# A two-layer graph attention kernel: the first layer's aggregation with the roles of features and masks exchanged

## The chip, the cores and the metric

The kernel runs on one core of a Trainium2 chip. The metric is the device time in microseconds (us). A core has five engines that run their own instruction streams and wait for one another through semaphores: TensorE (PE; its weight loads are shown as PEld), VectorE (DVE), ScalarE (ACT), GpSimd (POOL) and SyncE (SP), which here issues most DMAs.

## The reference

There are 4096 nodes with 128 features each, and a 4096 x 4096 int32 adjacency matrix that is symmetric, has ones on its diagonal and under one per cent ones elsewhere. Two attention layers follow one another, each with a residual and a layer norm.

```
H = x @ W_fc + b_fc;  s = H @ w_att[:128];  d = H @ w_att[128:]
x = layernorm(x + softmax(where(adj > 0, s_i + d_j + b_att, -1e9), over j) @ H)

h = x @ W;  e = leaky_relu(h @ a[:128] (of i) + h @ a[128:] (of j), slope 0.01)
x = layernorm(x + elu(softmax(where(adj > 0, e, -1e12), over j) @ h))
```

In the first layer the term of row i cancels in the softmax, so row i of the result is the sum of exp(d_j) H_j over the neighbours j, divided by the sum of exp(d_j): a product of the 0/1 mask with a matrix that is the same for all rows. The second layer has a weight for each pair (i, j).

## The kernel before

Rows of `x` are held as 32 tiles of 128. `layer_one` has three stages that overlap.

**Preparation.** In eight groups of four tiles, PE turns `x` (`turn_x`) and multiplies it with the weights (`h_ps`, L474), DVE adds constants to the logits (`logits`, L300 and L305), ACT takes the exponential (L214), and DVE weighs the features with it (L335). ACT, POOL and DVE split the float32 result into three bf16 parts (L218, L170, L222, L311). `h_ps` has two buffers, so the product of one group runs while another is weighed.

**Masks.** SP loads the adjacency in 128 pieces of 512 KB, each with 1024 columns of a row tile, into a ring of four pieces (three more tiles go early into parts of `store` that are not yet needed). DVE turns a piece into bytes of 0 or 64 (`convert`, L293), PE transposes 128 x 128 blocks of byte pairs as bf16 (`turn_mask`, L428, 16 a tile), and ACT copies the 2048 byte pairs of a tile from PSUM twice: to `stage` for this layer (L228) and to `store` for the second layer (L232). A byte of 64 is the number 2 in fp8, and the factor cancels in the softmax.

**Aggregation and finish.** For each row tile PE runs 32 matmuls (`aggregate`, L441). In each, 128 x 128 bytes of `stage` are the stationary operand (every second byte of a block), and 387 columns move: three bf16 parts of 128 features and the weight. DVE then sums the three parts (L363), divides, adds the residual, takes the layer norm (with POOL for the root, L183 and L185) and forms three dot products for the second layer (L386, L389), a tile at a time. Both run in a loop over pairs of tiles, and the finish of one tile runs beside the aggregation of the next. The last tile's finish lies in `layer_two` (`finish_first_layer`), beside the second layer's first work.

`layer_two` first spreads the rows' logits over the partitions with 32 float32 matmuls (`spread_sources`, L923), takes exponentials, and then runs over all j: ACT (L682) and DVE (L827) make 128 x 4096 weights from logits and `store`, and PE aggregates with float32 matmuls of 512 columns (L933; each is two records). Between the layers all engines meet at the end of the first layer's block. Each engine executes its stream in order; a wait on one instruction holds back everything behind it on that engine.

Of the kernel before, what the change touches and what calls it, by code (L numbers as in the profile page):

```python
# [15 lines left out]
P = 128  # L16
N = 4096
D = 128
TILES = N // P
PAIRS = TILES // 2  # L20
EARLY = 3
CHUNKS = 4
CW = N // CHUNKS
PARTS = 3
GROUP = 4
GROUPS = TILES // GROUP
SUMS_BANK = 5
# [15 lines left out]
def layer_one(nc, keep, x_rows, adj_rows, w_fc, b_fc, w_att, b_att, w_gat, a_gat):  # L43

    store, x_sb, sd1, lsum, sd0, w_out, ident, avec, banks = (keep[n] for n in (
        "store", "x_sb", "sd1", "lsum", "sd0", "w_out", "ident", "avec", "banks"))  # L50
    with ExitStack() as ctx:
        sb = lambda name, shape, dt: ctx.enter_context(nc.sbuf_tensor(name, shape, dt))
        sem = lambda name: ctx.enter_context(nc.semaphore(name))
        parts = sb("parts", [P, TILES, PARTS, D + 1], BF16)
        adj_sb = sb("adj_sb", [P, CHUNKS, CW], I32)
        mask8 = sb("mask8", [P, 2, N], U8)
        stage = sb("stage", [P, 2, N], U8)
        ident16 = sb("ident16", [P, P], BF16)
        w1sd = sb("w1sd", [P, 2], F32)
        bias_row = sb("bias_row", [P, D], F32)  # L60
        dconst = sb("dconst", [P, 2], F32)
        b_att_sb = sb("b_att_sb", [P, 1], F32)
        e_in = sb("e_in", [P, 2, GROUP], F32)
        eps = sb("eps", [P, 1], F32)
        minus_half = sb("minus_half", [P, 1], F32)
        sums = sb("sums", [P, D + 1], F32)
        linv = sb("linv", [P, 1], F32)
        held_l = sb("held_l", [P, 1], F32)
        y = sb("y", [P, D], F32)
        stats = sb("stats", [P, 6], F32)  # L70
        mv = sb("mv", [P, 2], F32)
        var = sb("var", [P, 1], F32)
        rstd = sb("rstd", [P, 1], F32)
        prod = sb("prod", [P, 3, D], F32)


        def late(tile, at, shape):
# [5 lines left out]


        early = [store[:, 8 + 4 * n:12 + 4 * n, :].rearrange("p t c -> p (t c)").bitcast(I32).rearrange(
            "p (a c) -> p a c", a=CHUNKS) for n in range(EARLY)]

        xT = [late(TILES - 1 - n, 0, [GROUP * P]) for n in range(2)]
        g32 = [late(TILES - 3 - n, 0, [GROUP, D + 1]) for n in range(3)]
        last_rep, att_row, gat_row = late(TILES - 6, 0, [P]), late(TILES - 6, 128, [2, D]), late(TILES - 6, 384, [2, D])  # L90
        w0, w1 = late(TILES - 7, 0, [D + 2]), late(TILES - 7, 256, [D])
        w_prod, w_prod1 = late(TILES - 7, 384, [2, D]), late(TILES - 7, 640, [2, D])

# [3 lines left out]
        acc = banks[:, SUMS_BANK - 1:SUMS_BANK + 1, :]  # L97
        hps = banks[:, 6:8, :]

        h_banks = [hps, turned[:, 1, :, :].rearrange("p q l -> p (q l)").bitcast(F32).rearrange("p (a c) -> p a c", a=2)]  # L100
        h_ps = [x[:, :, 0:2 * (D + 2)].rearrange("p a (b c) -> p a b c", b=2) for x in h_banks]

        spare = turned[:, 0, :, :].rearrange("p q l -> p (q l)").bitcast(F32)
        avec_ps, last_ps = spare[:, 0:256], spare[:, 256:384]
# [3 lines left out]
        adj_landed = [sem(f"adj_landed{c}") for c in range(CHUNKS)]  # L108
        early_landed = [[sem(f"early{n}_landed{c}") for c in range(CHUNKS)] for n in range(EARLY)]
        ident_ready, ident16_ready, consts_ready = sem("ident_ready"), sem("ident16_ready"), sem("consts_ready")  # L110
        pool_step = sem("pool_step")
        bias_added = sem("bias_added")
        w0_ready, w1sd_ready, w_made = sem("w0_ready"), sem("w1sd_ready"), sem("w_made")
        prep_step = sem("prep_step")
        x_turned, xT_ready, h_ready, e_in_ready, e_ready = (sem(n) for n in (
            "x_turned", "xT_ready", "h_ready", "e_in_ready", "e_ready"))
        g_ready, hi_ready, rest_ready, mid_ready, parts_ready = (sem(n) for n in (
            "g_ready", "hi_ready", "rest_ready", "mid_ready", "parts_ready"))
        chunk_done, mask_turned, staged, stored, sums_ready = (sem(n) for n in (
            "chunk_done", "mask_turned", "staged", "stored", "sums_ready"))  # L120
        acc_drained, tile_step, var_ready, var_step, rstd_ready, w_read = (sem(n) for n in (
            "acc_drained", "tile_step", "var_ready", "var_step", "rstd_ready", "w_read"))
        STEPS = 6
# [4 lines left out]

        block = ctx.enter_context(nc.Block())

        @block.sync
        def _(sp):
            load_x(sp, 0)
            sp.wait_ge(w_landed, 16 * 4)
            load_x(sp, 2)
            load_x(sp, 3)

            def load(q, b, landing=None, landed=adj_landed, wait=None):

                for c in range(CHUNKS):  # L140
                    if wait is not None:
                        sp.wait_ge(chunk_done, wait + c)
                    sp.dma_start((adj_sb if landing is None else landing)[:, c, :],
                                 adj_rows[q, b, :, c * CW:(c + 1) * CW]).then_inc(landed[c], 16)

            load(0, 0)
            load(0, 1, early[0], early_landed[0])
            load(1, 0, early[1], early_landed[1])
            load(1, 1, early[2], early_landed[2])
            load(2, 0, wait=1)  # L150
            load(2, 1, wait=CHUNKS * 4 + 1)
            with sp.Fori(3, PAIRS) as q:
                for b in range(2):
                    load(q, b, wait=CHUNKS * (2 * q + b - 1) + 1)

        @block.gpsimd
        def _(pool):
            nc.gpsimd.memset(ident[:, :], 0.0).then_inc(pool_step, 1)
            pool.wait_ge(pool_step, 1)
            nc.gpsimd.affine_select(out=ident[:, :], in_=ident[:, :], compare_op=ALU.not_equal, fill=1.0,  # L160
                                    base=0, pattern=[[-1, P]], channel_multiplier=1).then_inc(ident_ready, 1)
            pool.wait_ge(ident_ready, 1)
            nc.gpsimd.tensor_copy(ident16[:, :], ident[:, :]).then_inc(ident16_ready, 1)
            nc.gpsimd.memset(eps[:, :], EPS).then_inc(consts_ready, 1)
            nc.gpsimd.memset(avec[:, 2, :], 1.0 / D).then_inc(consts_ready, 1)
            nc.gpsimd.memset(minus_half[:, :], -0.5).then_inc(consts_ready, 1)
            for g in range(GROUPS):

                pool.wait_ge(hi_ready, g + 1)
                nc.gpsimd.tensor_tensor(g32[g % 3], g32[g % 3], parts[:, GROUP * g:GROUP * (g + 1), 0, :],  # L170
                                        ALU.subtract).then_inc(rest_ready, 1)

            pool.wait_ge(w_landed, 16 * 4)
            pool.wait_ge(x_turned, GROUPS)
            for g in range(GROUPS):
                xg = x_sb[:, GROUP * g:GROUP * (g + 1), :]
                nc.gpsimd.tensor_tensor(xg, xg, bias_row[:, :].rearrange("p (o d) -> p o d", o=1).to_broadcast(
                    [P, GROUP, D]), ALU.add).then_inc(bias_added, 1)

            def root(t):  # L180

                pool.wait_ge(var_ready, t + 1)
                nc.gpsimd.tensor_tensor(var[:, :], mv[:, 1:2], eps[:, :], ALU.add).then_inc(var_step, 1)  # L183
                pool.wait_ge(var_step, t + 1)
                nc.gpsimd.tensor_tensor(rstd[:, :], var[:, :], minus_half[:, :], ALU.pow).then_inc(rstd_ready, 1)  # L185

            with pool.Fori(0, TILES - 1) as t:
                root(t)

        @block.scalar  # L190
        def _(act):
            act.dma_start(w0[:, 0:D], w_fc).then_inc(w_landed, 16)
            act.dma_start(att_row.rearrange("p s d -> p (s d)"),
                          w_att.rearrange("(o d) -> o d", o=1).to_broadcast([P, 2 * D])).then_inc(w_landed, 16)
            act.dma_start(bias_row[:, :], b_fc.rearrange("(o d) -> o d", o=1).to_broadcast([P, D])
                          ).then_inc(w_landed, 16)
            act.dma_start(b_att_sb[:, :], b_att.to_broadcast([P, 1])).then_inc(w_landed, 16)
            load_x(act, 1)
            act.dma_start(w1, w_gat).then_inc(w1_landed, 16)
            act.dma_start(gat_row.rearrange("p s d -> p (s d)"), a_gat.rearrange("d o -> o d").to_broadcast([P, 2 * D])  # L200
                          ).then_inc(w1_landed, 16)

            def turn_out(g):

# [5 lines left out]
            def exp_logits(g):  # L210
                act.wait_ge(e_in_ready, g + 1)
                if g >= 3:
                    act.wait_ge(parts_ready, g - 2)
                nc.scalar.activation(g32[g % 3][:, :, D], e_in[:, g % 2, :], ACT.Exp).then_inc(e_ready, 1)  # L214

            def first_part(g):
                act.wait_ge(g_ready, g + 1)
                nc.scalar.copy(parts[:, GROUP * g:GROUP * (g + 1), 0, :], g32[g % 3]).then_inc(hi_ready, 1)  # L218
# [1022 lines left out]
```

## Time and profile before

| what | us |
|---|---|
| median of 3 runs (lowest to highest) | 505.25 (502.66 to 507.2) |
| profiled execution, first to last instruction (span) | 502.4 |
| PE busy, share of the span | 457.5, 91% |
| DVE busy, share of the span | 376.1, 75% |
| ACT busy, share of the span | 319.1, 64% |

No device time of its own is listed for the profiled execution beside its span; the three runs lie from 0.3 to 4.8 us above that span. The span counts from the first to the last instruction of the profiled execution. An engine is busy while one of its instructions executes; waiting and issuing DMAs is not counted. Matmuls are pipelined: the mean duration of one is longer than the distance between two, so the distance is read from a row that holds many in a line.

### The profile page before, as it was taken

The numbers are of one execution on the slowest core, as the hardware profiler recorded it, in microseconds if no ns is written. First come the engines' busy times: TensorE is split into PE (matmuls) and PEld (weight loads), VectorE is DVE, ScalarE is ACT, GpSimd is POOL, SyncE is SP. The second block draws the span as 40 slices with busy tenths as digits, with TensorE's granted clock in tenths as the row PEclk, the third lists the DMA queues.
The fourth block names the chain that finished last, engine by engine and source line by source line (L and its number), as shares of the span: only waits on it lengthen the run. The fifth ranks groups of instructions, "written<-read, shape, count | busy, mean of one in ns | idle before, by whom it ended". The sixth has DMA issues, their size and how long they took to land.

```text
span 502.4 us, 7635 instructions
## 1 busy us (share of the span) xinstructions
PE 457.5 (91%) x2280; PEld 255.3 (51%) x2280; DVE 376.1 (75%) x724; ACT 319.1 (64%) x344; POOL 124.0 (25%) x180
## 2 busy tenths in 40 slices
PE   5747999999999999999999999999999999999940
PEld 4624666666666666666744444444444444443430
DVE  2889888887888887888687776666666788888653
ACT  2574555555555555554597777788877777665551
POOL 0367111111111111111110000000000477779412
PEclk9997999999999999999999999999999999999995
DMA  7990599999998999891000000000000000000002
GB/s 206 405 407 23 173 335 333 334 333 326 321 322 317 332 335 338 305 337 72 0 3 0 0 0 0 0 0 0 0 0 0 0 21 22 21 22 23 0 0 65
DMA packets 23599, 71.95 MB, mean 143 GB/s; under 512 B 2464, under 2 KB 7200, under 8 KB 23584
## 3 DMA queue, kind: packets, MB, share of 16 engines
q1 hardware_dynamic: 22192, 70.79, 39.2%
q10 hardware_dynamic: 1392, 0.98, 0.8%
q8 instruction: 7, 0.11, 0.1%
q14 instruction: 8, 0.07, 0.0%
HBM read 69.67 MB, written 2.10 MB: 143 GB/s over the span
## 4 chain that ended last, share of the span: by engine, by line
PE 33%; DVE 7%; ACT 6%; POOL 4%; issue 0%; ACTq 0%; DVEq 0%
PE banks L933 32%; DVE ring L827 4%; ACT ring L682 2%; POOL y L614 2%; ACT y L712 2%; ACT ring L715 1%; DVE stats L862 1%; DVE y L848 1%; PE banks L923 1%; DVE mv L865 1%; POOL rstd L608 0%; POOL feats L622 0%; ACT y L759 0%; POOL feats L624 0%; PE banks L968 0%
## 5 line engine op out<-in xcount | busy, mean ns | idle before, releaser
L933 PE MATMUL banks<-ring,feats 128*128 128x512 f32 x512 | 223.5, 594 | 3.3 <-DVE ring L827 2.8
L827 DVE SCALAR_TENSOR_TENSOR ring<-ring,store 128x1536 f32<-128x1536 f32 x96 | 151.1, 1579 | 53.1 <-ACT ring L682 52.1
L441 PE MATMUL banks<-parts,stage 128*128 128x387 bf16 x1024 | 177.6, 331 | 1.5 <-ACT stage L228 1.5
L682 ACT ACTIVATE ring<-grow,minus,fac 128x1536 f32<-128x1536 f32 x96 | 145.7, 1528 | 44.0 <-PE banks L933 43.6
L933 PEld LDWEIGHTS banks<-ring,feats 128*128 128x128 f32 x512 | 95.8, 190 | 125.9 <-issue 115.0
L441 PEld LDWEIGHTS banks<-parts,stage 128*128 128x128 fp8e4 x1024 | 99.6, 99 | 68.8 <-issue 2.1
L228 ACT COPY stage<-banks 128x2048 uint16<-128x2048 uint16 x32 | 59.7, 1865 | 85.9 <-PE banks L428 85.9
L293 DVE TENSOR_SCALAR mask<-adj_sb 128x1024 uint8<-128x1024 int32 x116 | 78.5, 684 | 3.9 <-DMA adj_sb<-in_adj 3.9
L622 POOL TENSOR_SCALAR feats<-x_sb,low,nlow 128x127 f32<-128x127 f32 x32 | 26.5, 827 | 153.5 <-PE banks L933 143.3
L232 ACT COPY store<-banks 128x2048 uint16 (+1 forms) x32 | 59.9, 1871 | 0.0
L183 POOL TENSOR_TENSOR var<-mv,eps 128x1 f32<-128x1 f32 x31 | 16.2, 521 | 157.3 <-DVE mv L380 157.3
L428 PE MATMUL banks<-ident,mask 128*128 128x128 bf16 x512 | 36.7, 221 | 10.5 <-DVE mask L293 10.5
L428 PEld LDWEIGHTS banks<-ident,mask 128*128 128x128 bf16 x512 | 31.4, 98 | 17.6 <-DVE mask L293 11.6
L383 DVE TENSOR_SCALAR x_sb<-y,mv,rstd 128x128 f32 (+1 forms) x31 | 10.7, 346 | 22.5 <-POOL rstd L185 22.5
L389 DVE TENSOR_REDUCE sd<-prod 128x384 f32 (+1 forms) x31 | 17.2, 554 | 4.1
L614 POOL TENSOR_TENSOR y<-y,x_sb 128x512 f32<-128x512 f32 x6 | 13.4, 2226 | 23.9 <-DVE y L848 23.9
L386 DVE TENSOR_TENSOR prod<-x_sb,avec 128x384 f32<-128x384 f32 x31 | 17.3, 559 | 1.1
L185 POOL TENSOR_TENSOR rstd<-var,minus_half 128x1 f32<-128x1 f32 x31 | 17.0, 550 | 2.4
L363 DVE TENSOR_REDUCE sums<-banks 128x129 f32<-128x387 f32 x31 | 17.1, 552 | 0.0
L676 ACT ACTIVATE feats<-x_sb,nlow,low 128x127 f32 (+1 forms) x32 | 15.7, 490 | 2.2
L293 DVE TENSOR_SCALAR mask<-store 128x1024 uint8<-128x1024 int32 x12 | 15.2, 1302 | 0.0
L170 POOL TENSOR_TENSOR store<-store,parts 128x516 f32<-128x516 f32 x8 | 9.3, 1167 | 22.5 <-ACT parts L218 22.5
(95 smaller groups left out, 256.6 us busy)
## 6 DMA issues: line engine op xcount, KB each, us to landing
adj_sb<-in_adj SPq DMA_DIRECT2D x116, 512.0 KB, 4.6
store<-in_adj SPq DMA_DIRECT2D x12, 512.0 KB, 14.1
out_x<-y SPq DMA_DIRECT2D x8, 256.0 KB, 2.1
x_sb<-in_x SPq DMA_DIRECT2D x3, 512.0 KB, 6.2
x_sb<-in_x ACTq DMA_DIRECT2D x1, 512.0 KB, 6.3
store<-in_L_gnn_w_att ACTq DMA_DIRECT2D x1, 128.0 KB, 4.3
store<-in_L_gnn_a ACTq DMA_DIRECT2D x1, 128.0 KB, 6.6
store<-in_L_gnn_W_fc ACTq DMA_DIRECT2D x1, 64.0 KB, 3.0
```

The lines of the kernel that those rows point to most:

```text
L228: nc.scalar.copy(stage[:, s, :].bitcast(U16), turned[:, s].rearrange("p q l -> p (q l)").bitcast(U16)).then_inc(staged, 1)
L232: nc.scalar.copy(store[:, bass.ds(t, 1), :].rearrange("p t n -> p (t n)").bitcast(U16), turned[:, s].rearrange("p q l -> p (q l)").bitcast ...
L293: nc.vector.tensor_scalar(mask8[:, s, c * CW:(c + 1) * CW], land[:, c, :], 0.0, float(MASK_BYTE), ALU.is_gt, ALU.mult).then_inc(chunk_done, 1)
L386: step(nc.vector.tensor_tensor(prod[:, :, :], x_sb[:, bass.ds(t, 1), :].to_broadcast([P, 3, D]), avec[:, :, :], ALU.mult))
L389: nc.vector.tensor_reduce(sd1[:, bass.ds(t, 1), :].rearrange("p o c -> p (o c)"), prod[:, :, :], AX.X, ALU.add)
L428: last = nc.tensor.transpose(turned[:, s, c * (PAIRS // CHUNKS) + n, :], rows[:, n * P:(n + 1) * P], ident16[:, :])
L441: last = nc.tensor.matmul(acc[:, s, 0:PARTS * (D + 1)], stage[:, s, (j // 2) * 2 * P + j % 2:(j // 2 + 1) * 2 * P:2].bitcast(FP8), parts[: ...
L614: nc.gpsimd.tensor_tensor(y[:, rows(g), :], y[:, rows(g), :], x1[:, rows(g), :], ALU.add).then_inc(y_ready, 1)
L622: nc.gpsimd.tensor_scalar(feats[:, u, 0:D - 1], x1[:, j, 0:D - 1], low[:, j:j + 1], nlow[:, j:j + 1], ALU.mult, ALU.add)
L682: nc.scalar.activation(ring[:, at:at + (banks[1] - banks[0]) * BANK], grow[:, banks[0] * BANK:banks[1] * BANK], ACT.Relu, bias=minus1[:, : ...
L827: nc.vector.scalar_tensor_tensor(out=r, in0=r, scalar=1.0, in1=m, op0=ALU.add, op1=ALU.mult).then_inc(weights_ready, 1)
L933: ins = nc.tensor.matmul(accs[:, c, :], feats[:, u, :], ring[:, at + (c - banks[0]) * BANK:at + (c - banks[0] + 1) * BANK], start=first, s ...
```

## The change

The feature parts become the stationary operand: 128 x 128 bf16, three a tile of features. The masks become the moving operand, read as fp8 with a step of two bytes straight from `store`, for four row tiles at once: 512 columns, so 8 x 32 x 3 = 768 matmuls in place of 32 x 32 = 1024. The result in PSUM is then transposed (features by rows); after each group of four row tiles ACT copies it out (`take_sums`), and PE brings it back with four float32 matmuls of 131 columns (`rows_back`). The 128 feature columns of a part hold 127 centred features and the weight; the matrix `back` restores the last feature and gives the logits' dot products of the second layer as well. The copy to `stage` is gone. The finish runs over four tiles at a time, and the last group's finish lies within the first layer. `avec` and its products are gone, and so is POOL's adding of the bias to `x`.

In the preparation `h_ps` has one buffer, so the product of a group waits for the weighing of the group before. Between the groups, one half tile (2048 columns) is converted and turned for each group, so that four tiles are turned at its end. Loads are 64 pieces of 1 MB; they go to six slots, two in `adj_sb` and four in the last tiles of `store` until those tiles are needed. `mask8` holds three halves. SP no longer waits for the weights before it loads `x`. All loops of the layer are written out. `first_weights` is eight DVE operations behind the DMAs of both layers' weights and attention vectors, `take_weights` ten behind two small matmuls, `sums_in` eight behind `rows_back`; `k` below runs from 4 to 35.

```diff
+        h_ps = hps[:, :, 0:2 * COLS].rearrange("p a (b c) -> p a b c", b=2)
+        def masks(g, j):
+            return store[:, rows(g), 2 * P * (j // 2) + j % 2:2 * P * (j // 2 + 1):2].bitcast(FP8)
...
 @block.sync
+            load_x(sp, 0)
+            load_x(sp, 1)
+            load(0)
+            load_x(sp, 2)
+            load(1)
+            load_x(sp, 3)
+            for h in range(2, HALVES * TILES):
+                load(h)
...
 @block.scalar
-            def stage_mask(t, s, free):
...
+            def store_mask(t):
+                act.wait_ge(mask_turned, HALVES * (t + 1))
+                nc.scalar.copy(store[:, t, :].bitcast(U16), turned[:, t % 2].rearrange("p q l -> p (q l)").bitcast(U16)
+                               ).then_inc(stored, 1)
+            def take_sums(g):
+                act.wait_ge(pair_done, PAIRS * (g + 1))
+                if g >= 1:
+                    act.wait_ge(fin_ready, g)
+                nc.scalar.copy(sums[:, :], acc[:, g % 2, :]).then_inc(sums_out, 1)
+            def norm(g):
+                act.wait_ge(shift_ready, g + 1)
+                act.wait_ge(rstd_ready, g + 1)
+                for n in range(GROUP):
+                    last = nc.scalar.activation(x_sb[:, GROUP * g + n, :], y[:, n, :], ACT.Identity,
+                                                bias=shift[:, n:n + 1], scale=rstd[:, n:n + 1])
+                last.then_inc(normed, 1)
...
 @block.vector
+            def convert(h):
+                dve.wait_ge(adj_landed[slots[h]], 16 * (1 + sum(s == slots[h] for s in slots[:h])))
+                if h >= 3:
+                    dve.wait_ge(mask_turned, h - 2)
+                nc.vector.tensor_scalar(mask8[:, h % 3, :], landing(h), 0.0, float(MASK_BYTE), ALU.is_gt, ALU.mult
+                                        ).then_inc(converted, 1)
...
+            first_weights()
+            second_weights()
+            logits(0)
+            third_weights()
             for g in range(GROUPS):
+                weigh(g)
                 if g + 1 < GROUPS:
                     logits(g + 1)
+                convert(g)
                 if g >= 2:
                     last_part(g - 2)
             last_part(GROUPS - 2)
+            take_weights()
             last_part(GROUPS - 1)
+            for k in range(QUARTER, LAST):
+                g, s = k // QUARTER - 1, k % QUARTER
+                if k < TILES:
+                    convert(HALVES * k)
+                if k < TILES:
+                    convert(HALVES * k + 1)
+                if s == 1 and g >= 1:
+                    sums_in(g - 1)
+                if s == 2 and g >= 1:
+                    statistics(g - 1)
+                if s == 3 and g >= 1:
+                    shifts(g - 1)
+                if s == 0 and g >= 2:
+                    total(g - 2)
+            total(GROUPS - 2)
+            sums_in(GROUPS - 1)
+            statistics(GROUPS - 1)
+            shifts(GROUPS - 1)
+            total(GROUPS - 1)
...
 @block.tensor
+            def turn_mask(h):
+                t, c = h // HALVES, h % HALVES
+                if c == 0 and t >= 2:
+                    pe.wait_ge(stored, t - 1)
+                pe.wait_ge(converted, h + 1)
+                rows_ = mask8[:, h % 3, :].bitcast(BF16)
+                for n in range(PAIRS // HALVES):
+                    last = nc.tensor.transpose(turned[:, t % 2, c * (PAIRS // HALVES) + n, :],
+                                               rows_[:, n * P:(n + 1) * P], ident16[:, :])
                 last.then_inc(mask_turned, 1)
+            def aggregate(g, q):
+                if q == 0:
+                    pe.wait_ge(stored, GROUP * (g + 1))
+                    if g >= 2:
+                        pe.wait_ge(sums_out, g - 1)
+                if g == 0:
+                    pe.wait_ge(feat_ready, q // 2 + 1)
+                for j in range(2 * q, 2 * q + 2):
+                    for part in range(PARTS):
+                        last = nc.tensor.matmul(acc[:, g % 2, :], feat[:, j, part, :], masks(g, j),
+                                                start=(j == 0 and part == 0),
+                                                stop=(j == TILES - 1 and part == PARTS - 1))
+                last.then_inc(pair_done, 1)
+            def rows_back(g):
+                if g == 0:
+                    pe.wait_ge(back_ready, 1)
                 else:
+                    pe.wait_ge(fin_read, g)
+                pe.wait_ge(sums_out, g + 1)
+                for n in range(GROUP):
+                    last = nc.tensor.matmul(h_ps[:, n // 2, n % 2, :], sums[:, n * P:(n + 1) * P], back[:, :],
+                                            start=True, stop=True)
+                last.then_inc(fin_ready, 1)
...
             for g in range(GROUPS):
                 pe.wait_ge(xT_ready, g + 1)
+                if g >= 1:
+                    pe.wait_ge(g_ready, g)
                 for n in range(GROUP):
+                    last = nc.tensor.matmul(h_ps[:, n // 2, n % 2, :], xT[g % 2][:, n * P:(n + 1) * P], wcat,
                                             start=True, stop=True)
                 last.then_inc(h_ready, 1)
                 if g + 2 < GROUPS:
                     turn_x(g + 2)
+                if g >= 1:
+                    turn_mask(g - 1)
+            turn_mask(GROUPS - 1)
...
+            for k in range(QUARTER, LAST):
+                g, s = k // QUARTER - 1, k % QUARTER
+                if k < TILES:
+                    turn_mask(HALVES * k)
+                    if s == 3:
+                        turn_mask(HALVES * k + 1)
+                aggregate(g, QUARTER * s)
+                aggregate(g, QUARTER * s + 1)
+                if k < TILES and s < 3:
+                    turn_mask(HALVES * k + 1)
+                aggregate(g, QUARTER * s + 2)
+                aggregate(g, QUARTER * s + 3)
+                if s == 0 and g >= 1:
+                    rows_back(g - 1)
+            rows_back(GROUPS - 1)
...
 layer_two, vector
-            hold(FIRST_TILES)
-            finish_first_layer()
-            hold(LAST_TILES)
+            hold()
+            shift_features()
             first_share(0)
-            shift_features(1, LAST_TILES)
```

## Rows read from the trace of the kernel before

**Rows 1.** The page's first part, share of the span by engine.

```profile
PE 457.5 (91%) x2280; PEld 255.3 (51%) x2280; DVE 376.1 (75%) x724; ACT 319.1 (64%) x344; POOL 124.0 (25%) x180
```

**Rows 2.** Groups of instructions by line: first layer (busy us, mean ns, idle before).

```profile
L441 PE MATMUL banks<-parts,stage 128*128 128x387 bf16 x1024 | 177.6, 331 | 1.5 <-ACT stage L228 1.5
...
L441 PEld LDWEIGHTS banks<-parts,stage 128*128 128x128 fp8e4 x1024 | 99.6, 99 | 68.8 <-issue 2.1 <-ACT stage L228 1.7
...
L428 PEld LDWEIGHTS banks<-ident,mask 128*128 128x128 bf16 x512 | 31.4, 98 | 17.6 <-DVE mask L293 11.6 <-issue 1.1
...
L228 ACT COPY stage<-banks 128x2048 uint16<-128x2048 uint16 x32 | 59.7, 1865 | 85.9 <-PE banks L428 85.9
...
L293 DVE TENSOR_SCALAR mask<-adj_sb 128x1024 uint8<-128x1024 int32 x116 | 78.5, 684 | 3.9 <-DMA adj_sb<-in_adj 3.9
```

**Rows 3.** Stretches: us, then busy us (instructions) by engine, granted clock, DMA share, GB/s.

```profile
20.00:30.00 10.00, 5.63 (x48) 4.57 (x49) 7.88 (x21) 6.72 (x13) 3.38 (x3) 1.00 1.03 411
...
40.00:50.00 10.00, 7.64 (x46) 4.21 (x44) 10.00 (x11) 5.32 (x3) 7.27 (x5) 0.80 0.00 0
...
60.00:80.00 20.00, 20.00 (x162) 13.12 (x160) 16.83 (x45) 11.49 (x7) 3.28 (x6) 1.00 0.93 334
```

**Rows 4.** Instructions in order of time, steady state: start us, us, what.

```profile
54.34 5.49 PE L441 MATMUL banks<-parts,stage 128*128 128x387 bf16 x32
...
60.56 1.66 PE L441 MATMUL banks<-parts,stage 128*128 128x387 bf16 x9
...
231.06 10.81 PE L441 MATMUL banks<-parts,stage 128*128 128x387 bf16 x64
```

**Rows 5.** DMA issues: what, queue, count, size, median us from issue to landing.

```profile
store<-in_L_gnn_a ACTq DMA_DIRECT2D x1, 128.0 KB, 6.6
...
b_att_sb<-in_L_gnn_b_att ACTq DMA_DIRECT2D x1, 0.5 KB, 4.9
```

**Rows 6.** Instructions in order of time, first 50 us.

```profile
8.05 2.10 PE L474 MATMUL banks<-store 128*128 128x130 f32 x8 [0.76 <-DVE store L275]
...
17.50 1.13 PE L474 MATMUL banks<-store 128*128 128x130 f32 x8 [0.71 <-DVE store L335]
...
18.15 1.62 DVE L293 TENSOR_SCALAR mask<-adj_sb 128x1024 uint8<-128x1024 int32 x1
...
31.01 0.69 DVE L335 TENSOR_TENSOR store<-banks,store 128x512 f32<-128x512 f32 x1 [0.34 <-ACT store L214]
...
39.92 4.76 PE L441 MATMUL banks<-parts,stage 128*128 128x387 bf16 x16
```

**Rows 7.** Chain that ended last: start us, us, what; layer two and its end.

```profile
242.52 2.96 PE banks L923 x24
...
259.15 134.17 PE banks L933 x312
...
393.32 0.89 PE banks L968 x8
...
404.20 0.88 DVE stats L862 x4
...
405.10 0.38 DVE mv L865 x4
...
492.39 2.11 ACT y L759 x5
```

**Rows 8.** Instructions in order of time, the second layer's first operation.

```profile
242.20 0.26 DVE L774 TENSOR_SCALAR held<-sd 128x84 f32<-128x84 f32 x1 [0.47 <-PEq L51]
```

**Rows 9.** Groups by line again: prices for the work behind the last group.

```profile
L672 ACT COPY grow<-banks 128x512 f32<-128x512 f32 x5 | 2.8, 580 | 5.5 <-PE banks L933 5.5
...
L374 DVE SCALAR_TENSOR_TENSOR y<-sums,linv,x_sb 128x128 f32<-128x128 f32 x31 | 10.7, 345 | 0.1
...
L843 DVE RECIPROCAL linv<-linv 128x4 f32<-128x4 f32 x8 | 1.4, 178 | 0.3
...
L185 POOL TENSOR_TENSOR rstd<-var,minus_half 128x1 f32<-128x1 f32 x31 | 17.0, 550 | 2.4
```

More of the change, by code:

```diff
@@ L40, in views, with landing_slots @@
             out.rearrange("(q k b) f -> k q (b f)", k=P, b=2))
+PARTS = 3
+HALVES = 2
+HW = N // HALVES
+SLOTS = 6
+FREE_FROM = 24
+QUARTER = 4
+PREP_TILE = 20
+COLS = D + 3
+def landing_slots():
+    last = [-1] * SLOTS
+    slots, before = [], []
+    for h in range(HALVES * TILES):
+        free = [s for s in range(SLOTS) if s < 2 or FREE_FROM + 2 * (s - 2) > h // HALVES]
+        s = min(free, key=lambda n: (last[n], n))
+        slots.append(s)
+        before.append(last[s])
+        last[s] = h
+    return slots, before
 def layer_one(nc, keep, x_rows, adj_rows, w_fc, b_fc, w_att, b_att, w_gat, a_gat):
-    store, x_sb, sd1, lsum, sd0, w_out, ident, avec, banks = (keep[n] for n in (
-        "store", "x_sb", "sd1", "lsum", "sd0", "w_out", "ident", "avec", "banks"))
+    store, x_sb, sd1, lsum, sdq, w_out, ident, banks = (keep[n] for n in (
+        "store", "x_sb", "sd1", "lsum", "sdq", "w_out", "ident", "banks"))
     with ExitStack() as ctx:
@@ L114, in layer_one @@
[L114 to L120, printed above, removed]
@@ L132, in _, with load @@
         def _(sp):
+            def load(h):
+                if before[h] >= 0:
+                    sp.wait_ge(converted, before[h] + 1)
+                t, c = h // HALVES, h % HALVES
+                sp.dma_start(landing(h), adj_rows[t // 2, t % 2, :, c * HW:(c + 1) * HW]).then_inc(
+                    adj_landed[slots[h]], 16)
             load_x(sp, 0)
-            sp.wait_ge(w_landed, 16 * 4)
+            load_x(sp, 1)
+            load(0)
             load_x(sp, 2)
+            load(1)
             load_x(sp, 3)
[L138 to L154, printed above, removed]
+            for h in range(2, HALVES * TILES):
+                load(h)
         @block.gpsimd
@@ L231, in store_mask @@
-            def store_mask(t, s):
-                nc.scalar.copy(store[:, bass.ds(t, 1), :].rearrange("p t n -> p (t n)").bitcast(U16),
-                               turned[:, s].rearrange("p q l -> p (q l)").bitcast(U16)).then_inc(stored, 1)
-            def pair(q, first=False, last=False):
-                stage_mask(2 * q + 1, 1, not first)
-                store_mask(2 * q + 1, 1)
-                if not last:
-                    stage_mask(2 * q + 2, 0, True)
-                    store_mask(2 * q + 2, 0)
+                nc.scalar.copy(feat[:, rows(g), 1, :], g32[g % 4]).then_inc(mid_ready, 1)
@@ new lines, in statistics, with shifts @@
+            def statistics(g):
+                for n in range(GROUP):
+                    last = nc.vector.bn_stats(stats[:, n, :], y[:, n, :])
+                f_link(last, g, 3)
+                for n in range(GROUP):
+                    last = nc.vector.bn_aggr(mv[:, n, :], stats[:, n, :])
+                last.then_inc(var_ready, 1)
+            def shifts(g):
+                dve.wait_ge(rstd_ready, g + 1)
+                dve.wait_ge(var_ready, g + 1)
+                nc.vector.scalar_tensor_tensor(out=shift[:, :], in0=mv[:, :, 0], scalar=-1.0, in1=rstd[:, :],
+                                               op0=ALU.mult, op1=ALU.mult).then_inc(shift_ready, 1)
@@ L432, in ready @@
-            def ready(t, free):
-                pe.wait_ge(staged, t + 1)
-                if free:
-                    pe.wait_ge(acc_drained, t - 1)
-            def aggregate(s, tiles=range(TILES), first=False):
-                for j in tiles:
-                    if first and j % GROUP == 0:
-                        pe.wait_ge(parts_ready, j // GROUP + 1)
-                    last = nc.tensor.matmul(acc[:, s, 0:PARTS * (D + 1)],
-                                            stage[:, s, (j // 2) * 2 * P + j % 2:(j // 2 + 1) * 2 * P:2].bitcast(FP8),
-                                            parts[:, j, :, :].rearrange("p c f -> p (c f)"),
-                                            start=(j == 0), stop=(j == TILES - 1))
-                if j == TILES - 1:
-                    last.then_inc(sums_ready, 1)
```

494 lines of the change are left out of this document (207 added, 287 removed).

## The prediction

> **What bounds the kernel now.** I read the page's shares first: PE is busy for 91% of the span [rows 1]. Next the groups by line and the stretches: from 60 to 80 us PE is busy for 20.00 of 20.00 us at full clock, while the DMA engines move 334 GB/s; earlier, in the preparation, they moved 411 GB/s [rows 3]. So loading has room in the first layer's steady state and PE has none. Then the order of time: PE aggregates in one line until 231.06 + 10.81 = 241.87 us [rows 4], and the second layer's first operation starts at 242.20 [rows 8]. Nothing lies between, because the last tile's finish runs in the second layer beside its first work. From there the chain of waits is PE's again [rows 7]. The kernel's time is therefore: when PE's first-layer stream gets going, how long it is, and the gap up to 242.20. ACT's copies to `stage` take 59.7 us [rows 2], but ACT waits 85.9 us for PE in that line, so they bound nothing.
>
> **The change part by part.**
>
> *Aggregation.* It is 1024 matmuls of 387 columns now (396,288 columns) and 768 of 512 after (393,216): PE has the same work to stream. 64 in a line take 10.81 us, of which one lasts 0.33 [rows 2, 4], so the distance is (10.81 - 0.33) / 63 = 166 ns, 5 ns over 387 / 2.4. No row shows one-byte data as the moving operand. The second layer's records of 512 float32 columns take 134.17 / 312 = 430 ns, two passes of 215 [rows 7]. So a matmul of 512 columns costs 215 (2 ns over 512 / 2.4) to 218 (5 ns over). I take 217: 768 x 0.217 = 166.7 us, against 1024 x 0.1664 = 170.4. The gain of the turn itself is under 4 us.
>
> *Transposes.* A tile's period is 60.56 - 54.34 = 6.22 us; less 32 x 0.166 that leaves 0.90 for 16 transposes, 56 ns each [rows 4]. They stay. After the preparation, 28 tiles are left to be turned: 448 x 0.056 = 25.1 us (at 128 / 2.4 each it would be 23.9).
>
> *rows_back.* New on PE: seven within the stream, each four float32 matmuls like the 0.89 us of L968 [rows 7]: 7 x 0.9 = 6.3 us.
>
> *Start of the stream.* Here the change costs. Before, the first row tile can be aggregated once it alone is turned; after, four must be turned and stored, and their eight conversions sit on DVE inside the feature loop. The first product with the weights starts at 8.05 now [rows 6]. After, it waits for both layers' vectors: the fourth DMA in line then takes 6.6 us, not 4.9 [rows 5], so +1.7; and six more small DVE operations, between 0.18 [rows 9] and 0.69 us [rows 6], at 0.27 are +1.6. Hence 11.35; that product takes 2.10 [rows 6], two logit operations 0.36, `third_weights` 0.5: the first weighing starts at 14.3. A turn of the loop is then one chain, because `h_ps` has a single buffer: weigh 0.69, product on PE 1.13 [rows 6], logits 0.36, conversion of 2048 columns 2 x 0.684 = 1.37 [rows 2], last part (weigh's shape) 0.69, hand-overs 0.2, in all 4.44. Two turns lack the last part (3.75), and the first product still runs at half the pace (+0.97). The eighth weighing starts at 14.3 + 7.5 + 0.97 + 5 x 4.44 = 45.0. Behind it on DVE, ahead of anything PE can use: weigh 0.69, a conversion 1.37, two last parts 1.38, ten operations of `take_weights` 1.9, a last part 0.69, and the conversion of tile 4's first half 1.37, for which PE's first `turn_mask` waits: 52.6 with a hand-over. PE by then has had nothing to do for some 4 us. At 39.92 us, after a similar stretch, 16 matmuls took 4.76 us [rows 6] in place of 16 x 0.166 = 2.66, with the granted clock at 0.80 in that stretch [rows 3]: part of it at 1.2 GHz. So +2.1.
>
> The stream ends at 52.6 + 166.7 + 25.1 + 6.3 + 2.1 = 252.8, where it now ends at 241.87: 10.9 later.
>
> *The last group's finish.* Now 0.33 us separate the stream's end from 242.20. After, the last group goes through every engine before the layers can meet: copy of the sums 0.58 [rows 9], `rows_back` 0.9, on DVE four small operations 0.18 each and four of 0.345 [rows 9] = 2.1, statistics 0.88 + 0.38 [rows 7], two POOL operations of 0.55 [rows 9] = 1.1, shift 0.18, four activations 4/5 x 2.11 = 1.69 [rows 7], the row total 0.69, the meeting 0.47 [rows 8], a dozen hand-overs 0.6: 9.6 us. The second layer's first operation comes at 262.4, 20.2 later. PE is idle through most of that, so `spread_sources` may start at 1.2 GHz: the 2.96 us of its first three banks [rows 7] could double; bounds 0 and +3, I take 2. From there on the second layer is unchanged.
>
> *Costed at nothing.* The `stage` copies and the finish by single tiles leave ACT and DVE, which waited for PE; no other work waited for them. Loading: a tile of 2.1 MB in about 6.2 us is 338 GB/s, as now, covered by the 411 seen; without that cover a tile would cost what its load takes. DVE's `sums_in` waits for `rows_back` at the end of a group's first quarter, and the conversions of the quarter after next queue behind it: 2.1 + 1.37 = 3.5 us, covered by the 6.1 us of PE's quarter between; without the cover, up to 2 us for each of seven groups. SP's loads are issued six halves ahead and wait for conversions alone; POOL does less than now.
>
> **The sum** is 20.2 + 2 = +22 us on the profiled span of 502.4. The median of the runs, 505.25, lies 2.85 above that span, and the same is assumed after: 527. By ends: with no delay from the DMAs, the loop's first product at full pace, matmuls at 215, transposes at 53, no clock cost and fewer hand-overs, +9 to +11: 514. With every product of the loop at 2.10 (+6.8), every conversion blocked as the one at 18.15 was, 1.62 in place of 0.68 [rows 6] (+7.5), and 3 us of load stalls, it is +40: 545.
>
> **Rivals.**
>
> *A, faster: 512 one-byte columns stream in less than a column per cycle.* The place is the 768 matmuls; break-even is at 217 - 22,200 / 768 = 188 ns, a gain of 1% at about 181. Against: both matmul forms in the trace go at 2.4 columns per ns, never above [rows 4, 7]; for: the moving bytes are half of what bf16 has, and no row has that form. If loading took over, the 24 tiles not landed by 52.6 would need 2.1 MB / 411 GB/s = 5.1 us each, then about 4 us to turn the last and some 13 for the last group: hold at about 206, 36 earlier: 469. By itself stands: the Trainium skill, "TensorE: Matmul & The Clock Gate", section "Back-to-back issue gap", gives a sustained spacing of about 131 ns for 512 columns, which would lead to this case. The trace does not agree: its spacing is 215 per 512 columns [rows 7], and the same page's section "Weight-path perf modes" says fp8 runs at bf16 speed in this mode.
>
> *B, no change: the preparation hides the wait for the product.* If DVE's own work, 0.69 + 0.36 + 1.37 + 0.69 = 3.1 a turn, set the pace, the stream would start near 41, and with the clock kept up and the low ends of the rest, it would come to about 509. Against: one buffer orders weigh, product and logits strictly; before, with two, DVE could overlap them.
>
> *C, far slower: reading every second byte halves the moving rate.* 768 x 0.217 = +167 more: 694. Against: the weight loads of L441 read the same two-byte step, in 99 ns, and those of L428, without a step, in 98 [rows 2]. By itself stands: the Trainium skill, "SBUF — State Buffer", section "Door 1: The DMA port swizzle", says that full rate needs at least two hits in a 16-byte line; eight would fall in each here, which no run shows yet.
>
> **How the numbers follow.** The forecast has 0.74, B 0.13, A 0.09, C 0.04. Within 1% means 500 to 510, about what a measurement of this kernel can tell from no change. So faster 0.09, same 0.13, slower 0.78. The likeliest case gives 527, its own range is 514 to 545; to hold 8 in 10 with B's edge the range is 508 to 545.
>
> **What would show it.** In the changed profile: aggregation of x768 at 215 to 218 ns in a line; the first of it near 53 us and the last near 253; a turn of the feature loop of 4.4 us; the second layer's first operation some 9.6 us behind the last matmul; PE's clock below 1.00 just ahead of both starts. The prediction is wrong if the stream starts before 42 us, if the spacing is below 188, or if PE waits for masks or loads between the groups.

## The result: slower, and where the time went

The changed kernel takes 529.96 us (median of 4 runs, 529.15 to 531.52) against 504.13 for the kernel before: a ratio of 1.0505, 95% interval 1.0471 to 1.0539. The forecast was 527, within 508 to 545. The profiled execution has a span of 529.5 us and took 531.52 itself. The forecast let PE's stream begin with the turn of tile 4's first half, and so does the table.

| step (us) | forecast | measured |
|---|---|---|
| first weighing of features | 14.3 | 19.6 |
| seven turns of the feature loop | 30.7 | 31.9 |
| eighth weighing to the turn of tile 4 | 7.6 | 7.2 |
| turn of tile 4, start of PE's stream | 52.6 | 58.7 |
| length of PE's stream | 200.2 | 199.1 |
| last aggregation to the second layer's first operation | 9.6 | 9.4 |
| second layer's first operation | 262.4 | 267.3 |
| slower start of the second layer | +2.0 | +2.9 |
| span against before | +22.2 | +27.1 |

The start, in the changed kernel's instructions in order of time (start, duration, engine, line, what; in brackets the idle time before and what ended it). L309 is the first operation on the weights, L511 the product of a group, L367 the weighing, L472 a turn of masks, L485 the aggregation:

```profile
13.68 0.42 DVE L309 TENSOR_TENSOR store<-store 128x256 f32<-128x256 f32 x1 [13.68 <-DMA store<-in_L_gnn_a]
...
16.18 2.11 PE L511 MATMUL banks<-store 128*128 128x131 f32 x8 [9.18 <-DVE store L318]
...
19.61 0.68 DVE L367 TENSOR_TENSOR store<-banks,store 128x508 f32<-128x508 f32 x1
...
29.29 1.13 PE L511 MATMUL banks<-store 128*128 128x131 f32 x8
...
42.38 2.09 PE L511 MATMUL banks<-store 128*128 128x131 f32 x8 [0.19 <-DVE store L367]
...
51.52 0.68 DVE L367 TENSOR_TENSOR store<-banks,store 128x508 f32<-128x508 f32 x1
...
58.74 1.01 PE L472 MATMUL banks<-ident,mask 128*128 128x128 bf16 x8 [3.55 <-DVE mask L304]
...
59.54 2.75 PE L485 MATMUL banks<-store,feat 128*128 128x512 fp8e4 x6
```

VectorE waits for the second layer's attention vector until 13.68. The first weighing follows at 19.61, the eighth at 51.52, the turn of tile 4 at 58.74 and the first aggregation only at 59.54, when the kernel before was about to end its third tile (54.34 + 5.49) [rows 4]. The product takes 2.11 us at first, 1.13 at 29.29 and again 2.09 at 42.38, in place of the 1.13 assumed for all but the first [rows 6]. The DMA issues (what, queue, count, size, us from issue to landing) show the load that came late:

```profile
store<-in_L_gnn_a ACTq DMA_DIRECT2D x1, 128.0 KB, 11.3
```

The same load took 6.6 us before [rows 5]. The stretches (us, then busy us and instructions of PE, PEld, DVE, ACT, POOL; granted clock, DMA share, GB/s) show the clock:

```profile
30.00:40.00 10.00, 5.85 (x48) 5.03 (x47) 6.27 (x13) 5.65 (x11) 3.35 (x3) 0.91 0.89 338
40.00:50.00 10.00, 6.55 (x34) 5.17 (x32) 5.39 (x11) 4.85 (x9) 2.31 (x2) 0.50 0.66 226
50.00:60.00 10.00, 4.07 (x30) 3.50 (x31) 9.93 (x20) 5.79 (x7) 1.38 (x1) 0.50 0.64 229
...
260.00:270.00 10.00, 2.38 (x11) 2.38 (x12) 4.01 (x19) 2.20 (x7) 3.77 (x15) 0.68 0.01 2
270.00:280.00 10.00, 10.00 (x61) 8.80 (x61) 3.09 (x3) 7.64 (x11) 0.00 (x0) 0.81 0.00 0
```

From 40 to 60 us TensorE is granted 0.50, the 1.2 GHz level; in the 10 us before it had been busy for 5.85. The kernel before had 0.80 from 40 to 50 us and then ran at full clock [rows 3]. It falls again between the layers, where TensorE idles 7.86 us ahead of the spreading (below). The lines of the aggregation and of the turns from 59.5 to 258 us (busy us, mean ns, idle before and its releasers):

```profile
L485 PE MATMUL banks<-store,feat 128*128 128x512 fp8e4 x768 | 175.2, 381 | 0.0
L472 PE MATMUL banks<-ident,mask 128*128 128x128 bf16 x443 | 33.1, 220 | 0.1
```

Once the stream runs, PE idles 0.0 us in front of L485 and 0.1 in front of the turns. The masks and the loads keep up. The end of the first layer, in order of time:

```profile
247.78 10.09 PE L485 MATMUL banks<-store,feat 128*128 128x512 fp8e4 x46
...
257.91 0.59 ACT L255 COPY sums<-banks 128x512 f32<-128x512 f32 x1 [9.29 <-PE banks L485]
...
258.64 1.13 PE L497 MATMUL banks<-back,sums 128*128 128x131 f32 x8 [0.77 <-ACT sums L255]
...
263.17 1.01 POOL L188 TENSOR_TENSOR rstd<-var,minus_half 128x4 f32<-128x4 f32 x1
...
264.40 1.64 ACT L261 ACTIVATE x_sb<-y,shift,rstd 128x128 f32<-128x128 f32 x4 [5.91 <-DVE shift L411]
...
267.31 0.26 DVE L800 TENSOR_SCALAR held<-sd 128x64 f32<-128x64 f32 x1 [0.54 <-PEq L65]
...
267.62 10.34 PE L927 MATMUL banks<-ident,held 128*128 128x128 f32 x64 [7.86 <-DVE held L800]
...
277.80 7.46 PE L937 MATMUL banks<-ring,feats 128*128 128x512 f32 x17
```

46 aggregations take 10.09 us, of which one lasts 0.38: (10.09 - 0.38) / 45 = 216 ns, where 387 columns took 166 [rows 2, 4]. From the end at 257.87 the last group passes through ScalarE (L255, L261), TensorE (L497), VectorE and GpSimd (L188, at 263.17) until the second layer begins at 267.31. Its spreading of the logits then takes 10.34 us, and the first aggregation of the second layer starts 10.5 us after its first operation; before it was 7.6 (249.83 in that trace). Behind that point both executions need about 252 us.

### The profile page after: what moved, and what is told of

The parts are those of the page before. It is cut to its first block and busy times, and to the rows that moved or that the text cites. A ratio compares the mean times of both kernels' runs of the same rounds, so it can differ in the third digit from the quotient of the medians.

```text
span 529.5 us, 5994 instructions
## 1 busy us (share of the span) xinstructions
PE 468.1 (88%) x2086; PEld 246.2 (46%) x2086; DVE 303.8 (57%) x497; ACT 278.8 (53%) x350; POOL 96.4 (18%) x148
## 5 line engine op out<-in xcount | busy, mean ns | idle before, releaser
L485 PE MATMUL banks<-store,feat 128*128 128x512 fp8e4 x768 | 175.2, 381 | 0.0
L248 ACT COPY store<-banks 128x2048 uint16<-128x2048 uint16 x32 | 59.7, 1865 | 100.6 <-PE banks L472 100.6
L485 PEld LDWEIGHTS banks<-store,feat 128*128 128x128 bf16 x768 | 73.5, 98 | 79.8 <-issue 1.7
L304 DVE TENSOR_SCALAR mask<-store 128x2048 uint8<-128x2048 int32 x38 | 45.9, 1221 | 18.1 <-PE banks L472 17.7
L472 PE MATMUL banks<-ident,mask 128*128 128x128 bf16 x512 | 40.6, 227 | 13.4 <-DVE mask L304 13.3
L472 PEld LDWEIGHTS banks<-ident,mask 128*128 128x128 bf16 x512 | 34.6, 102 | 26.1 <-DVE mask L304 9.3
L304 DVE TENSOR_SCALAR mask<-adj_sb 128x2048 uint8<-128x2048 int32 x26 | 31.6, 1221 | 21.8 <-PE banks L472 16.9
L511 PE MATMUL banks<-store 128*128 128x131 f32 x64 | 14.4, 394 | 12.3 <-DVE store L318 9.2
L261 ACT ACTIVATE x_sb<-y,shift,rstd 128x128 f32<-128x128 f32 x32 | 13.2, 484 | 16.0 <-DVE shift L411 16.0
L511 PEld LDWEIGHTS banks<-store 128*128 128x128 f32 x64 | 12.4, 287 | 14.0 <-DVE store L318 9.6
L927 PE MATMUL banks<-ident,held 128*128 128x128 f32 x64 | 10.3, 341 | 7.9 <-DVE held L800 7.9
L207 POOL TENSOR_TENSOR store<-store,feat 128x512 f32<-128x512 f32 x8 | 9.5, 1183 | 42.8 <-ACT feat L240 42.8
L255 ACT COPY sums<-banks 128x512 f32<-128x512 f32 x8 | 4.7, 586 | 23.2 <-PE banks L485 23.2
## 6 DMA issues: line engine op xcount, KB each, us to landing
store<-in_L_gnn_a ACTq DMA_DIRECT2D x1, 128.0 KB, 11.3
```

What stands on the lines that cost most here:

```text
L248: nc.scalar.copy(store[:, t, :].bitcast(U16), turned[:, t % 2].rearrange("p q l -> p (q l)").bitcast(U16)).then_inc(stored, 1)
L261: last = nc.scalar.activation(x_sb[:, GROUP * g + n, :], y[:, n, :], ACT.Identity, bias=shift[:, n:n + 1], scale=rstd[:, n:n + 1])
L304: nc.vector.tensor_scalar(mask8[:, h % 3, :], landing(h), 0.0, float(MASK_BYTE), ALU.is_gt, ALU.mult).then_inc(converted, 1)
L472: last = nc.tensor.transpose(turned[:, t % 2, c * (PAIRS // HALVES) + n, :], rows_[:, n * P:(n + 1) * P], ident16[:, :])
L485: last = nc.tensor.matmul(acc[:, g % 2, :], feat[:, j, part, :], masks(g, j), start=(j == 0 and part == 0), stop=(j == TILES - 1 and part ...
L511: last = nc.tensor.matmul(h_ps[:, n // 2, n % 2, :], xT[g % 2][:, n * P:(n + 1) * P], wcat, start=True, stop=True)
```

## Experiments

A measured time is the median of four runs (of eight in the last experiment). The kernel before took 503.83 us beside the first four experiments and 504.27 beside the last two, against 504.13 above, and the runs of one kernel lie up to 4.7 us apart. For the third and the fourth experiment the interval of the ratio overlaps that of the changed kernel, 1.0471 to 1.0539, so there the traces carry the reading.

### The small loads first

```diff
             load_x(sp, 0)
+            sp.wait_ge(w_landed, 16 * 4)
             load_x(sp, 1)
             load(0)
```

> SyncE waits for the four weight loads before it issues anything but the first piece of x. Theory (the small loads landed late because 5 MB of x and adjacency shared the DMA engines with them, and the start of the stream is one chain behind them): the attention vector lands near 8.5 us instead of 13.7, the first weighing starts near 14.5 instead of 19.6, the first aggregation near 54.5 instead of 59.5, and the time falls by 5 us to about 525. Rival 1 (the 128-row broadcast is slow by itself): first weighing still near 19, time 530. Rival 2 (the start of the stream is set by the loading of the masks): weighing earlier, first aggregation still near 59.5, time 530.

Measured: 524.00 us, ratio 1.0385 (1.0355 to 1.0415), 6.0 less than the changed kernel. Instructions in order of time (L310 first operation on the weights, L368 weighing, L486 aggregation), and the DMA issue:

```profile
7.71 0.42 DVE L310 TENSOR_TENSOR store<-store 128x256 f32<-128x256 f32 x1 [7.71 <-DMA store<-in_L_gnn_a]
...
13.20 0.68 DVE L368 TENSOR_TENSOR store<-banks,store 128x508 f32<-128x508 f32 x1
...
45.61 0.68 DVE L368 TENSOR_TENSOR store<-banks,store 128x508 f32<-128x508 f32 x1
...
53.63 4.10 PE L486 MATMUL banks<-store,feat 128*128 128x512 fp8e4 x12
```

```profile
store<-in_L_gnn_a ACTq DMA_DIRECT2D x1, 128.0 KB, 5.4
```

The vector lands after 5.4 us instead of 11.3, the first weighing comes 6.4 earlier, the first aggregation 5.9 earlier, and the time follows one for one. The load is not slow by itself, and the masks' loading does not set the start. Both rivals fall. That the large loads beside it hold it up is shown; in which part of their common way they do is not.

### The conversion in the gap

```diff
                 weigh(g)
+                convert(g)
                 if g + 1 < GROUPS:
                     logits(g + 1)
-                convert(g)
```

> In the feature loop the conversion stands ahead of the next logits, so that VectorE converts while TensorE makes the product. Theory (one chain through the single product buffer, with the conversion lengthening it): a turn falls from 4.56 us by one conversion of 1.22 to about 3.3, first aggregation near 51, time down by 8 to about 522. Rival (VectorE's own work, or TensorE at 1.2 GHz, sets the pace of a turn): turn over 4.2 us, time above 527.

Measured: 522.07 us, ratio 1.0356 (1.0318 to 1.0393), 7.9 less. In order of time, one turn and the first aggregation (L367 weighing, L304 conversion, L511 product):

```profile
32.55 0.69 DVE L367 TENSOR_TENSOR store<-banks,store 128x508 f32<-128x508 f32 x1 [0.18 <-ACT store L236]
33.16 1.31 DVE L304 TENSOR_SCALAR mask<-store 128x2048 uint8<-128x2048 int32 x1
...
33.39 1.13 PE L511 MATMUL banks<-store 128*128 128x131 f32 x8 [1.14 <-DVE store L367]
...
36.02 0.67 DVE L367 TENSOR_TENSOR store<-banks,store 128x508 f32<-128x508 f32 x1
...
50.98 4.79 PE L485 MATMUL banks<-store,feat 128*128 128x512 fp8e4 x12
```

The conversion and the product now run side by side (33.16 and 33.39). The eight weighings start from 19.29 to 42.64, 3.34 us a turn instead of 4.56, and the aggregation starts 8.6 earlier. The gain of 1.22 a turn has the size of one conversion, but not all of it came that way: TensorE was granted 1.00 from 30 to 40 us, where the changed kernel had 0.91. Over 1.13 us each, the seven products between the first and the eighth weighing took 1.3 us in all here and 4.3 there, so some 3 of the 8.6 us are the clock's. The chain through the single buffer stands; of the rival, a pace set by VectorE's own work falls, since that work is the same in both, and TensorE at 1.2 GHz holds for that part.

### Tile 4 ahead of the matrices

```diff
-            last_part(GROUPS - 2)
-            take_weights()
-            last_part(GROUPS - 1)
             for k in range(QUARTER, LAST):
...
                     convert(HALVES * k)
+                if k == QUARTER:
+                    last_part(GROUPS - 2)
+                    last_part(GROUPS - 1)
                 if k < TILES:
                     convert(HALVES * k + 1)
+                if k == QUARTER:
+                    take_weights()
```

> Behind the feature loop VectorE converts the first half of tile 4 first and makes the matrices for the way back only after the second half. Theory (TensorE's first turn behind the preparation waits for this conversion): first aggregation 2.7 us earlier, near 56.8, where the store of tile 3 becomes the last to arrive; time about 527. Rival (the feature parts or the store are what it waits for already): no change, 530.

Measured: 527.47 us, ratio 1.0451 (1.0419 to 1.0484), 2.5 less. In order of time (L367 weighing, L372 last part, L304 conversion, L248 store of tile 3, L474 turn, L487 aggregation):

```profile
51.99 0.68 DVE L367 TENSOR_TENSOR store<-banks,store 128x508 f32<-128x508 f32 x1
...
53.72 1.65 DVE L372 TENSOR_TENSOR feat<-store,feat 128x512 bf16<-128x512 f32 x1
...
55.28 1.22 DVE L304 TENSOR_SCALAR mask<-store 128x2048 uint8<-128x2048 int32 x1
55.37 1.86 ACT L248 COPY store<-banks 128x2048 uint16<-128x2048 uint16 x1
...
56.64 1.01 PE L474 MATMUL banks<-ident,mask 128*128 128x128 bf16 x8 [0.99 <-DVE mask L304]
...
57.45 4.90 PE L487 MATMUL banks<-store,feat 128*128 128x512 fp8e4 x11
```

The aggregation starts at 57.45, 2.1 earlier, though the eighth weighing came 0.5 later in this execution (51.99): between the two lie 5.5 us instead of 8.0, and those 2.6 less are close to the 2.7 expected. So the conversion was what TensorE waited for. The store of tile 3 ends at 57.23 and the turn of tile 4's first half at about 57.45: the two now arrive together, and no more was to be had this way. The last part at 53.72 took 1.65 us instead of 0.69 beside an operation of GpSimd (53.44 to 54.81), and the conversion came behind it.

### Work for TensorE in the gap

```diff
             rows_back(GROUPS - 1)
+            for n in range(30):
+                nc.tensor.matmul(banks[:, 2, :], feat[:, 0, 0, :], masks(0, 0), start=True, stop=True)
```

> 30 matmuls of 512 columns that nobody reads follow the last rows_back, into a PSUM bank that is free, to keep TensorE busy through the last group's finish (they are extra work and change no result). Theory (the gap lets the clock fall to 1.2 GHz, and the spreading of the logits pays for it): the granted clock stays at 1.00 from 258 to 268 us, the 64 records of the spreading take 7.4 us instead of 10.3, time down by 2.9 to about 527. Rival (the spreading is long because it is spread over other waits): records still 10.3 us, time 530.

Measured: 527.09 us, ratio 1.0468 (1.0434 to 1.0503), 2.9 less. In order of time (L929 spreads the logits), and the stretch of the gap:

```profile
259.00 6.64 PE L540 MATMUL banks<-store,feat 128*128 128x512 fp8e4 x30
...
266.71 0.26 DVE L802 TENSOR_SCALAR held<-sd 128x64 f32<-128x64 f32 x1 [0.54 <-PEq L65]
...
267.02 7.41 PE L929 MATMUL banks<-ident,held 128*128 128x128 f32 x64 [1.39 <-DVE held L802]
```

```profile
260.00:268.00 8.00, 6.62 (x35) 3.33 (x33) 3.45 (x17) 2.00 (x6) 2.37 (x10) 1.00 0.01 2
```

With 6.64 us of matmuls that nobody reads, the clock stays at 1.00 and the spreading takes 7.41 us instead of 10.34. The rival falls. The gap's second price is the clock, and its size is 2.9.

### All four

> The four edits before together. Theory (they act on one path and one behind another): 530.0 - 6.1 - 8.0 - 2.5 - 2.9 = about 510.5, the first aggregation near 43.5 us; what is left against the kernel before, some 7 us, is the way back (6.3 us on TensorE), the finish of the last group (9.4), less what the start and the matmuls give back. Rival (behind the shortened chain another wait comes last at once, the loads or the store of tile 3): first aggregation 47 or later, time 514 or more.

Measured: 513.06 us, ratio 1.0196 (1.0147 to 1.0244), 16.9 less than the changed kernel; it is still 2.0% above the kernel before. The four alone gave 6.0 + 7.9 + 2.5 + 2.9 = 19.3. In order of time (L245 cast of the second part, L249 store of tile 3, L488 aggregation, L932 spreading):

```profile
42.40 0.62 ACT L245 CAST feat<-store 128x512 bf16<-128x512 f32 x1 [1.56 <-POOL store L208]
42.92 1.86 ACT L249 COPY store<-banks 128x2048 uint16<-128x2048 uint16 x1
...
44.84 4.56 PE L488 MATMUL banks<-store,feat 128*128 128x512 fp8e4 x12 [2.46 <-ACT store L249]
...
227.97 15.70 PE L488 MATMUL banks<-store,feat 128*128 128x512 fp8e4 x72
...
253.12 0.26 DVE L805 TENSOR_SCALAR held<-sd 128x64 f32<-128x64 f32 x1 [0.54 <-PEq L65]
...
253.43 7.41 PE L932 MATMUL banks<-ident,held 128*128 128x128 f32 x64 [1.39 <-DVE held L805]
```

The aggregation starts at 44.84, not 43.5: TensorE waited 2.46 us for the store of tile 3, which ends at 44.78. So the rival was partly right: a new wait does come last, though it cost less than it said. The store itself stands in ScalarE's stream behind the cast at 42.40, which waited 1.56 us for GpSimd; what the other order would give was not tried. The stream ends at 227.97 + 15.70 = 243.67, 1.8 us behind the kernel before, and the second layer begins at 253.12, 10.9 behind. What is left there is almost only the last group's finish: 9.45 us where the kernel before has 0.33 [rows 8]. The profiled span is only 8.1 us above that of the kernel before, mostly because 2.4 us less pass behind the last activations (see the end).

### The kernel before, with the bias added in portions

```diff
-            for g in range(GROUPS):
+            def add_bias(g):
...
-            with pool.Fori(0, TILES - 1) as t:
+            add_bias(0)
+            for t in range(TILES - 1):
                 root(t)
+                if t % GROUP == 0 and t // GROUP + 1 < GROUPS:
+                    add_bias(t // GROUP + 1)
...
```

> The kernel before with one edit: GpSimd adds the bias to four tiles of x at a time, each just ahead of its use, instead of to all 32 in one line from 33.9 to 47.3 us; the loops of VectorE and GpSimd are written out for it. Theory (the line of adds is what makes 11 conversions there take 1.75 us instead of 0.68, and TensorE waits for them): these conversions take 0.7 us, the first full aggregation of 32 matmuls starts near 41 instead of 48.1 us, time down by 6 to 8 to about 497, better than both kernels; the part of the gain in the changed kernel that came from dropping these adds would then be had without the turn. Rival (the loads or the third feature part come last): no change, 504.

Measured: 500.46 us, ratio 0.9930 (0.9910 to 0.9951): faster than both kernels, by 3.8 us or 0.7% against the kernel before. In order of time (L296 conversion, L431 turn, L444 aggregation of 32, L177 GpSimd's adds, L777 the second layer's first operation), and the line of the early conversions (count, duration ns min/median/max):

```profile
33.80 2.95 DVE L296 TENSOR_SCALAR mask<-store 128x1024 uint8<-128x1024 int32 x3
...
37.28 2.49 DVE L296 TENSOR_SCALAR mask<-store 128x1024 uint8<-128x1024 int32 x4
...
42.54 5.49 PE L444 MATMUL banks<-parts,stage 128*128 128x387 bf16 x32
...
123.88 1.26 POOL L177 TENSOR_TENSOR x_sb<-x_sb,bias_row 128x512 f32<-128x512 f32 x1
...
130.31 0.40 PE L431 MATMUL banks<-ident,mask 128*128 128x128 bf16 x4 [0.24 <-DVE mask L296]
...
226.69 10.82 PE L444 MATMUL banks<-parts,stage 128*128 128x387 bf16 x64
...
237.83 0.27 DVE L777 TENSOR_SCALAR held<-sd 128x84 f32<-128x84 f32 x1 [0.71 <-PEq L51]
```

```profile
L296 DVE TENSOR_SCALAR mask<-store x12: 660/681/1750, 31.7 to 45.2; 128x1024 uint8<-128x1024 int32 x12
```

The median of these 12 conversions falls from 1749 ns in the trace of before, where seven of them were slow and not the eleven expected, to 681, and the first full aggregation starts at 42.54 instead of 48.12. The start gives 5.6 us; the second layer begins only 4.4 earlier, because the stream took 195.0 us instead of 193.8. The adds, now spread, are the likely cause: the five from 98.59 on, one for every four tiles, each fall beside a tile whose aggregation starts 6.6 to 7.0 us before the next, where 6.22 is usual, with TensorE waiting for a conversion as at 130.31. That was not tried by itself. The gain of 3.8 falls short of the 6 to 8 expected, which took the start at 41 and the stream as unchanged.

## Why the prediction was right, and where it missed

**Right in direction and mechanism.** The turn itself gained little: 768 matmuls at 216 ns are 165.7 us, forecast 166.7, against 170.4 before. The start of the stream and the last group's finish were named as the costs, and the four edits show them: three move the first aggregation, and the time follows it within 0.7 us; the fourth moves the spreading alone.

**The step that missed: the start of the stream,** 58.7 in place of 52.6, in two terms. The delay by the weights was put at 1.7 us, from the landing times of a kernel whose SyncE holds most of the large loads back until the weights are there [rows 5]. In that kernel VectorE's first operation on the weights started at 7.12:

```profile
7.12 0.43 DVE L273 TENSOR_TENSOR store<-store 128x256 f32<-128x256 f32 x1 [7.12 <-DMA b_att_sb<-in_L_gnn_b_att]
```

In the changed kernel it starts at 13.68, so the term measures 6.6 (13.68 - 7.12), not 1.7. The change takes SyncE's wait away; the prediction asked what SyncE's loads wait for, and not which loads they hold up. The first weighing came at 19.6, 5.3 later than forecast, and the first experiment gives 6.4 back with the one wait. The second term is the clock in the feature loop. Of the seven products between the first and the eighth weighing, one was counted at 1.2 GHz, +0.97; four took over 2 us and one 1.67, which is 4.3 us over 1.13 each. The rest of a turn was shorter than forecast: turns at full clock took 4.24 and 4.29 (28.47, 32.71, 37.00), not 4.44. So the seven together missed by only 1.2: two errors that partly cancelled, by luck.

**Right sizes.** The eighth weighing to the turn of tile 4 took 7.2 (7.6), the finish 9.4 (9.6). Within the finish the POOL root was 1.01 + 0.20 us where 1.1 stood. The slower start of the second layer was put at 2 within 0 and 3; it is 2.9, and the spreading at 1.2 GHz makes it, as the fourth experiment shows.

**The sum.** The span rose by 27.1, not 22.2: +6.1 for the start, -1.1 for the stream, -0.2 for the finish, +0.9 for the start of the second layer, -0.9 behind it. That the median came within 3 us of the 527 is in part luck. The forecast put the median 2.85 above the profiled span, from the kernel before; it lies 0.5 above it, because the profiled execution was the longest of the four runs. The medians stand 25.8 apart.

**Rivals.** A falls: with one-byte columns moving, the spacing is 216 ns, and not below a column per cycle (512 / 2.4 = 213). Its 469 us does not come out of its own terms either: 52.6 + 24 x 5.1 + 4 + 13 and a finish of 9.6 put the second layer at 202, not 206. The Trainium skill's sustained figure of about 131 ns ("TensorE: Matmul & The Clock Gate", section "Back-to-back issue gap") does not hold here; the formula that it gives for a single warm matmul, N / 2.4 + 2.5 ns, does. C falls by the same number: reading every second byte costs nothing. By the rule of two hits in a 16-byte line ("SBUF — State Buffer" of the Trainium skill, section "Door 1: The DMA port swizzle") that was to be expected, and the trace agrees, with 216. B falls in the change as it was made, and its mechanism is what the second experiment builds: with the conversion beside the product, the loop runs at 3.34 a turn, near the 3.1 that B gave to VectorE's own work.

The covers that were costed at nothing held, the loading and the conversions queued behind `sums_in`: in its stream PE idles 0.0 us in front of L485 and 0.1 in front of the turns.

## What to carry to other kernels

Before turning an aggregation round, count columns on the bound engine: if they are the same, the gain is at most the overhead between matmuls, and the larger group is paid for twice, once when the first group must be complete and once when the last has nothing beside it. A wait in front of large loads can be what lets the small ones land early; ask which loads it keeps apart before removing it. A gap on TensorE can have a second price in the clock behind it, here 2.9 us, and matmuls that nobody reads can be cheaper than that price.

## What the runs showed of the hardware

- A 128 KB load landed after 11.3 us with the large loads issued beside it and after 5.4 with these held back; the load of 0.5 KB for `b_att_sb` took 11.5 and 5.2.
- A bf16 stationary with fp8 moving at a step of two bytes streams 512 columns in 216 ns.
- Conversions from int32 to bytes on VectorE take 0.68 us for 1024 columns alone and 1.75 beside a line of GpSimd's adds.
- From the last activations of the chain to the end of the span it was 7.9 us in the kernel before and 7.8 in the changed kernel (521.74 to 529.5), but 5.5 in the fourth and the fifth experiment (518.56 to 524.1, 504.97 to 510.5); no run shows why. Two spans can differ by some 2 us for that alone, so the instructions' own starts were compared.
